# Recommendation tower on one core: later gathers for the second batch tile, and xk of layer 0 selected by TensorE in the first

**Trace summary.** The page is one execution under the profiler, slowest core; times in us unless marked ns, Lnnn a source line. Parts: engine busy times, 40 slices in busy tenths (PEclk is TensorE's granted clock), DMA queues, the critical chain, the costliest instruction groups (busy, mean ns, idle before and its releaser), DMA issues. The chain is left out here.

```text
span 639.6 us, 9217 instructions
## 1 busy us (share of the span) xinstructions
PE 597.1 (93%) x3394; PEld 217.3 (34%) x3394; DVE 580.6 (91%) x541; ACT 353.1 (55%) x550; POOL 502.2 (79%) x360
## 2 busy tenths in 40 slices
PE   4866999999999699999999999989999999999998
PEld 4631322222342134423343224323342234322444
DVE  6913999899999799999999999989999999979993
ACT  0113484646755467545765666636755666656751
POOL 6774569599888888898888888897888896658770
PEclk9978899999999899999999999999999999999999
DMA  5289998990399908992499728992599728990000
GB/s 126 68 161 224 228 208 200 237 244 8 42 239 217 217 9 175 235 236 66 76 243 220 177 25 181 220 229 66 93 232 208 183 28 223 200 246 7 1 2 1
DMA packets 89040, 95.96 MB, mean 150 GB/s; under 512 B 59830, under 2 KB 67795, under 8 KB 88995
## 3 DMA queue, kind: packets, MB, share of 16 engines
q1 hardware_dynamic: 78594, 91.23, 65.0%
q0 software_dynamic: 7552, 1.95, 3.1%
q10 hardware_dynamic: 2848, 2.18, 1.1%
HBM read 91.92 MB, written 3.94 MB: 150 GB/s over the span
## 5 line engine op out<-in xcount | busy, mean ns | idle before, releaser
L934 DVE TENSOR_TENSOR z<-xk,x0rep 128x1024 f32<-128x1024 f32 x460 | 525.7, 1210 | 43.3 <-DMA x0rep<-x_rows 26.8
L650 PE MATMUL acc<-z,w_sb 128*64 128x512 f32 x1840 | 439.7, 602 | 23.6 <-DVE z L934 21.1
L482 POOL TENSOR_TENSOR z_pool<-x0rep,xk_copy 128x1024 f32<-128x1024 f32 x116 | 275.6, 2378 | 58.9 <-PE acc L650 30.1
L429 POOL DMA_INDIRECT emb<-tbl,idx x236 | 225.9, 957 | 62.1 <-issue 55.4
L650 PEld LDWEIGHTS acc<-z,w_sb 128*64 128x64 f32 x1840 | 124.6, 137 | 305.2 <-issue 159.6
L761 ACT ACTIVATE xk<-xk_copy 32x1024 f32<-32x1024 f32 x128 | 130.5, 1019 | 98.0 <-DVE z L934 96.8
L650 PE MATMUL acc<-z_pool,w_sb 128*64 128x512 f32 x464 | 119.5, 593 | 0.0
L772 ACT ACTIVATE xk_copy<-acc 64x512 f32<-64x512 f32 x128 | 75.2, 588 | 2.4 <-PE acc L650 1.2
L754 ACT ACTIVATE xk<-lay 128x1024 f32<-128x1024 f32 x16 | 16.4, 1028 | 86.5 <-DVE z L934 58.9
L650 PEld LDWEIGHTS acc<-z_pool,w_sb 128*64 128x64 f32 x464 | 32.8, 137 | 63.5 <-issue 61.1
L733 ACT ACTIVATE xk<-xk_copy 128x1024 f32<-128x1024 f32 x31 | 31.8, 1026 | 9.6 <-DVE z L934 9.2
(11 more groups left out here) (54 smaller groups left out, 123.5 us busy)
## 6 DMA issues: line engine op xcount, KB each, us to landing
x0rep<-x_rows SPq DMA_DIRECT2D x128, 512.0 KB, 18.0
lay<-x_rows SPq DMA_DIRECT2D x32, 512.0 KB, 11.3
emb<-tbl,idx POOLq DMA_INDIRECT x236
squares<-x_rows SPq DMA_DIRECT2D x16, 128.0 KB, 13.6
x_rows<-emb SPq DMA_DIRECT2D x7, 256.0 KB, 4.8
x_rows<-emb SPq DMA_DIRECT2D x9, 128.0 KB, 6.0
w_wrap<-w ACTq DMA_DIRECT2D x4, 128.0 KB, 6.4
w_sb<-w ACTq DMA_DIRECT2D x8, 64.0 KB
```

The costliest lines, as they stand in the source:

```text
L429: pool.indirect_dma_start(out=emb[:, i % 2, m, :], out_offset=None, in_=tables[m], in_offset=bass.IndirectOffsetOnAxis(ap=idx[:, i, m:m + ...
L482: pool.tensor_mul(z_pool[:, (count - 1) % POOL_RING, :], x0rep[:, g % X0_GROUPS, slot, :], xk_copy[:, side, :]).then_inc(z_pool_ready, 1)
L650: mm = pe.matmul(bank[c * H:(c + 1) * H, :], w[:, tile, :], src[:, c * COLS:(c + 1) * COLS], start=(k == 0), stop=last)
L934: dve.tensor_mul(z[:, (count - 1) % RING, :], xk[:, bank, :], src).then_inc(z_ready, 1)
```

**Old kernel.**

| | before |
|---|---|
| median of 3 runs | 637.13 us |
| lowest and highest | 635.71, 638.64 us |
| profiled execution, own time | 641.48 us |
| its span | 639.6 us |
| TensorE busy | 597.1 us (93%) |
| VectorE busy | 580.6 us (91%) |
| GpSimd busy | 502.2 us (79%) |
| ScalarE busy | 353.1 us (55%) |
| mean granted clock of TensorE | 0.984 |

**Computes.**

```python
e = jnp.stack([tbl_m[ids[:, m]] for m in range(32)], axis=1)      # (1024, 32, 16)
xk = x0 = e
for W in (W0, W1, W2):                                            # (32, 32 or 64, 64)
    xk = relu(einsum('bmd,bhd,mhk->bkd', x0, xk, W))
    outs.append(sum(xk, axis=2))
h = concatenate([outs..., dense_ctx], axis=1)                     # (1024, 208)
h = maximum(h @ W_top1 + b_top1, 0); h = maximum(h @ W_top2 + b_top2, 0)
y = h @ W_top3
```

**Modification.** The second tile's gathers start only after all picks are done. Eight are issued at once; each of the other sixteen waits for a step count of TensorE, and they are placed between GpSimd's products of phases 1 and 3, as SPREAD says. In the first tile, lay isn't loaded and ScalarE doesn't copy it: the 48 rows of a side go to squares, and TensorE multiplies them with a 0/1 matrix for each layout, into xk. ScalarE squares the rows afterwards. The first side's rows are loaded ahead of its x0rep, the second side's behind the first side's slot 3.

```diff
+AT_ONCE = 8
+SPREAD = {1: (6, 1, 5), 3: (1, 4, 4, 5)}
+SELECTED = ((0, 0, A), (0, 0, Bs))
+SELECT_AT = 8
...
+                rows = X_ROWS if (i, 0, side) in SELECTED else M
+                sp.dma_start(squares[0:rows, side, :],
+                             bass.AP(x0_rows, columns(i, side), [[PITCH, rows], [1, WIDE]])).then_inc(rows_in[side], 16)
...
-                load_lay(i, side, 0)
+                if not selected:
+                    load_lay(i, side, 0)
...
+                    if slot == 3 and (i, side) == (0, A) and (0, 0, Bs) in SELECTED:
+                        load_rows(0, Bs)
...
             pool.wait_ge(idx_in, 16)
-            for m in GATHERED[1]:
+            pool.wait_ge(picked, len(PICKS))
+            for m in GATHERED[1][:AT_ONCE]:
                 gather(1, m, gathered[1])
...
+                if j == 1:
+                    pool.wait_ge(step_done, 1 + 2 * GATHERED[1][AT_ONCE:].index(m))
                 gather(j, m, gathered[j % 2])
...
+                spread_late = GATHERED[1][AT_ONCE:]
+                if n in SPREAD:
+                    here = sum(SPREAD[1])
+                    early = [(2, m) for m in range(EARLY // 2)]
+                    later = [(1, m) for m in spread_late[:here]] if n == 1 else [(1, m) for m in spread_late[here:]] + early
...
-                    more = -(-len(later) * (c + 1) // len(mine))
+                    more = sum(SPREAD[n][:c + 1]) if n in SPREAD else -(-len(later) * (c + 1) // len(mine))
...
+                for j, m in later[done:]:
+                    gather_later(j, m)
...
+            def select_rows(n, layout):
+                i, _, side = PHASES[n]
+                pe.wait_ge(rows_in[side], 16 * (i + 1))
+                for c in range(BLOCKS):
+                    for half in range(2):
+                        op = pe.matmul(xk[halves[half], layout, c * COLS:(c + 1) * COLS], select[:, layout, halves[half]],
+                                       squares[:, side, c * COLS:(c + 1) * COLS], start=True, stop=True)
+                op.then_inc(xk_ready[layout], 1)
...
             keep_busy(4, top)
+            pe.wait_ge(constants, 3)
+            pe.wait_ge(matched, 4 * len(PICKS))
+            for layout in range(len(E_SHIFT)):
+                select_rows(0, layout)
...
+                if n and PHASES[n] in SELECTED:
+                    pe.wait_ge(z_ready, last_use(n - 1, 1))
+                    select_rows(n, 1)
                 for k, (who, tile, _, _) in enumerate(STEPS[n]):
+                    if k == SELECT_AT and PHASES[n + 1:n + 2] and PHASES[n + 1] in SELECTED:
+                        pe.wait_ge(z_ready, last_use(n, 0))
+                        select_rows(n + 1, 0)
...
+            def square_selected(n):
+                for turn in range(TURNS):
+                    act.wait_ge(xk_ready[turn], n + 1)
+                i, _, side = PHASES[n]
+                square(i, side)
...
                 if n == 1:
+                    square_selected(n - 1)
                     fill_first_at_once(n)
...
                 if n != 1:
                     fill_first(n)
+                if n == NUMBER[0, 0, Bs] + 1:
+                    square_selected(n - 1)
```

More of the change, by code:

```diff
@@ L199, in build @@
         picked_sb = sb("picked_sb", [P, 2, P])
+        select = sb("select", [P, len(E_SHIFT), P])
         layer_out = sb("layer_out", [P, OUTS, COLS])
@@ L294, in build, with lays_before @@
         block = stack.enter_context(nc.Block())
+        def lays_before(i, side):
+            return sum((j, 0, side) not in SELECTED for j in range(i + 1))
         def copied_before(n):
@@ L348, in load_rows @@
                     sp.wait_ge(cleared, 1)
-                sp.dma_start(squares[0:M, side, :],
-                             bass.AP(x0_rows, columns(i, side), [[PITCH, M], [1, WIDE]])).then_inc(rows_in[side], 16)
+                rows = X_ROWS if (i, 0, side) in SELECTED else M
+                sp.dma_start(squares[0:rows, side, :],
+                             bass.AP(x0_rows, columns(i, side), [[PITCH, rows], [1, WIDE]])).then_inc(rows_in[side], 16)
             def load_x0(i, side, slot):
@@ L363, in load_side @@
                     sp.wait_ge(step_done, STEP_ENDS[NUMBER[i - 1, 0, side]])
-                if i > 0:
+                selected = (i, 0, side) in SELECTED
+                if i > 0 or (selected and side == A):
                     load_rows(i, side)
-                load_lay(i, side, 0)
+                if not selected:
+                    load_lay(i, side, 0)
                 for slot in range(SLOTS):
@@ L375, in load_side @@
                     load_x0(i, side, slot)
-                    if slot == 1:
+                    if slot == 1 and not selected:
                         load_lay(i, side, 1)
-                    if slot == 2 and i == 0:
+                    if slot == 2 and i == 0 and not selected:
                         load_rows(i, side)
+                    if slot == 3 and (i, side) == (0, A) and (0, 0, Bs) in SELECTED:
+                        load_rows(0, Bs)
             sp.wait_ge(gathered_first[0], 16 * len(FIRST_GATHERS[0]))
@@ L440, in _ @@
                       allow_small_or_imprecise_dtypes=True).then_inc(counted, 1)
+            for n, first in enumerate(E_SHIFT):
+                pool.iota(select[:, n, :].rearrange("p (g e) -> p g e", e=PER_GROUP), [[2, GROUPS], [2, PER_GROUP]],
+                          base=first, channel_multiplier=-1, allow_small_or_imprecise_dtypes=True).then_inc(counted, 1)
             pool.wait_ge(idx_first_in, 16)
@@ L462, in _ @@
                     continue
-                if layer == 1:
+                spread_late = GATHERED[1][AT_ONCE:]
[3 more added lines that the diff above has]
+                    later = [(1, m) for m in spread_late[:here]] if n == 1 else [(1, m) for m in spread_late[here:]] + early
+                elif layer == 1:
                     later = [(i + 1, m) for m in range(EARLY, M)] if 1 <= i < NT - 1 else []
@@ L466, in _ @@
                     later = [(i + 2, m) for m in range(EARLY)] if i < NT - 2 else []
-                later = later[side * len(later) // 2:(side + 1) * len(later) // 2]
+                if n not in SPREAD:
+                    later = later[side * len(later) // 2:(side + 1) * len(later) // 2]
                 mine = [k for k, step in enumerate(STEPS[n]) if step[0] == "pool"]
@@ L719, in square @@
                 act.activation(of_side, of_side, ACT.Square).then_inc(squares_ready, 1)
+            def square_selected(n):
[3 more added lines that the diff above has]
+                square(i, side)
             def fill_first(n):
+                if PHASES[n] in SELECTED:
+                    return
                 i, layer, side = PHASES[n]
@@ L727, in fill_first @@
                 if layer == 0:
-                    act.wait_ge(lay_in[side][0], 16 * (i + 1))
+                    act.wait_ge(lay_in[side][0], 16 * lays_before(i, side))
                     src = lay[:, side, 0, :]
@@ L748, in fill_second @@
                     act.wait_ge(z_ready, last_use(n - 1, 1))
-                if n == 0:
-                    act.wait_ge(matched, 4 * len(PICKS))
                 if layer == 0:
-                    act.wait_ge(lay_in[side][1], 16 * (i + 1))
+                    act.wait_ge(lay_in[side][1], 16 * lays_before(i, side))
                     act.activation(xk[:, 1, :], lay[:, side, 1, :], ACT.Copy).then_inc(xk_ready[1], 1)
@@ L877, in _ @@
             dve.memset(squares[:], 0.0).then_inc(cleared, 1)
-            dve.wait_ge(counted, len(line_of) + 2)
-            for it in (ident_f, spread_d):
+            dve.wait_ge(counted, len(line_of) + 2 + len(E_SHIFT))
+            for it in (ident_f, spread_d, select):
                 dve.tensor_single_scalar(it[:], it[:], 0.0, ALU.is_equal).then_inc(constants, 1)
```

**Predicted.** The prediction saw TensorE busy 93% and VectorE 91% of the span, with transfers bounding the opening. It summed 637.1 + 6.6 (late last product) - 1.0 (later recovery) = 642.7 us, predicting 642.5 us, range 635.5 to 647.5.

**Outcome.** New time over old: 1.0198, so slower.

| | before | changed |
|---|---|---|
| median of 10 runs | 636.28 us | 648.16 us |
| lowest and highest | 634.43, 641.85 us | 645.83, 655.14 us |
| profiled execution, own time | 641.48 us | 646.17 us |
| its span | 639.6 us | 644.3 us |
| TensorE busy | 597.1 us (93%) | 602.9 us (94%) |

The changed kernel is slower: the ratio is 1.0198, with a 95% interval of 1.0154 to 1.0242.

What follows compares the result with a forecast made beforehand.

Steps and rivals of the forecast that it cites:

- The opening gains about 3 us at the start of layer 1: Opening: without four 512 KB lay loads, and with TensorE selecting xk, layer 1 starts some 3 us earlier.
- 1.5 us of it is left when layer 2 begins: Start of side A's layer 2: perhaps 1.5 us remains; the second selection and late GpSimd products take the rest.
- The queue of 14 gathers and 8 products takes 36.0 us: GpSimd from side A's layer 2 through the next phase: 14 x 1.24 + 8 x 2.33 = 36.0 us.
- The last product comes 6.6 us late: GpSimd's last product of the phase after side A's layer 2 comes at 122.4 us, against 115.83 needed: 6.6 us late.
- VectorE's ring doesn't hide it: VectorE's ring of six cannot hide the lateness, because the next layer 2 needs this phase's accumulator copied; no separate size.
- Later stretches give back 1 us: After that phase, later stretches may recover a microsecond, entered in the sum as -1.0 us.
- The strongest way to the other side: Opening's whole 4 us gain carries past layer 1, gather waits fall in GpSimd's idle time: about 634 us; faster by over 0.5%: 0.16.

**Why the prediction had the direction and cause, and too small a size.**

The main cause of the loss is GpSimd's order of work. The change puts fourteen gathers, where six stood, between the start of the first tile's layer 2 on side A and the last product that GpSimd owes the next phase, and lets some of them wait for TensorE's steps. In the trace no product overlaps or overtakes a gather, so the products come late; TensorE waited 8.5 us for them at four places, and that next phase ended 9.8 us later than before. With the selection kept and the gathers issued as before, the kernel took 633.2 us, and with the order of the gathers alone it took 645.5 us, against 636 to 638 us for the kernel before.

- **The opening gains about 3 us at the start of layer 1.** The two traces agree: 59.95 instead of 62.77 us, with the selection starting at 46.23 us behind the filler and taking 1.72 us for each later layout, as forecast. That the selection makes the gain they don't show: with the gathers' order changed and no selection, the first accumulator was copied 2.6 us earlier than before, against 2.8 us in the changed kernel.
- **1.5 us of it is left when layer 2 begins.** Wrong, and the first part of the missing size. TensorE began that phase's first step at 87.1 us in both kernels. On the way it now had two selections of 1.72 us each, and waited 0.3 us for a product of GpSimd and 1.0 us for the squares, a wait that the prediction didn't have; before, it had waited 1.1 us for VectorE there. With the selection kept and the gathers as before it began 2.4 us earlier than either, but that execution was 1.6 us ahead of the changed kernel's in the opening already.
- **The queue of 14 gathers and 8 products takes 36.0 us.** Right: it ran from 88.44 to 124.55 us, 36.1 us. A gather holds GpSimd for 0.94 us with 0.30 us ahead of it. The Trainium skill, "Perfetto Trace Analysis", section on the SWDGE (GPSIMD) DMA instruction, says that the profiled interval of such a DMA is the time in which GpSimd's processors write its descriptors, and ends before the data has moved. The trace agrees with the second half: the second tile's last gather ended at 95.84 us, and the store that waits for its rows was issued at 97.29 us. No run here shows the descriptors.
- **The last product comes 6.6 us late.** This is the step that failed, a term of the sum too small. It was 9.8 us when TensorE took it. The head start of 1.5 us was not there, the first gather left about 0.5 us behind the step that released it, and TensorE took the last product 1.1 us after it was finished, because over the last five products TensorE needs 2.58 us from one to the next (three steps of 0.86 us), and GpSimd makes one in 2.33 us. 6.6 + 2.0 + 1.1 is 9.7 us.
- **VectorE's ring doesn't hide it.** Right: VectorE stopped on full buffers for 7.7 us and then 5.4 us more for the copied accumulator.
- **Later stretches give back 1 us.** Not borne out, a second term that was off. The medians differ by 11.9 us, 2.1 more than the 9.8 of this stretch. In the profiled pair the distance shrinks to 4.7 us by the end, but VectorE waited 8.6 us for x0rep after 110 us in that execution of the kernel before, which was 5.2 us above its median, and 4.6 us in that of the changed kernel. One trace of each cannot say where the last 2 us of the medians arise; that stays open. Counted from its own start, a median of three runs of 637.1 us, the sum forecast 5.6 us more, and 11.9 us more were measured.

The strongest way to the other side was a gain in the opening carried through, with 634 us. The selection with the gathers left alone takes that time (633.2 us), and the gathers' order is what prevents it. The two parts don't add: the selection gains 0.75% alone and the order of gathers costs 1.1% alone, but together they cost 2.0%. Why, no trace shows. In that of the changed kernel the accumulator of side B's layer 1 was copied 0.9 us earlier than in that of the gathers' order alone, so the difference of their medians does not arise in this stretch of the traces. Seen is only that the changed kernel's lead from the opening was gone when layer 2 of side A began.

Waits and places both count. Without the waits for steps the kernel took 643.0 us: the products came 4.4 to 4.9 us earlier, but five gathers still stood ahead of the next phase's first product, and TensorE waited 4.0 us there. With only the last five gathers moved behind the next phase's products it took 647.0 us, although that phase ended 3.3 us earlier: the third tile's loads left only 0.6 us earlier, and VectorE and ScalarE then waited for them. That these waits ate the gain is read from one trace, not tested. With both edits it took 639.0 us, 0.4% more than the kernel before, and TensorE's wait for GpSimd in this stretch fell to 0.7 us.

**What to carry to other kernels.**

Count a helper engine's queue between two points that its consumer fixes, and compare its length with the lead that it has: here eight more gathers of 1.24 us, and a queue that started about 4 us later because its first gather waited for the consumer and a product now stood behind it, met a lead of 5.6 us. A gather that waits for a step of the consumer blocks every product behind it, so such waits belong where nothing urgent follows. Before moving such work later, look at what its data feeds: the stretch may be repaired and time lost again one tile on, as the traces here suggest.

**What the runs showed of the hardware that was not expected.**

After its idle times TensorE ran slower for a while. In the changed kernel three steps took 4.44 us after a wait of 3.19 us, where four took 3.60 us before it. The granted clock was 0.67 from 99.5 to 103 us, a mean between its two levels (0.50 is 1.2 GHz, 1.00 is 2.4 GHz), and had been 1.00 from 92.0 to 96.3 us. It cost nothing there, since GpSimd's next product came later still. It did cost time in three other kernels:

- With the order of the gathers alone, and in the changed kernel without the waits for steps, a wait of 4.0 us stood ahead of five products that GpSimd then made without a gap. The clock was 0.50 for the next 5.1 us, and TensorE took the last of the five 13.1 and 13.2 us after the first, against 10.4 us in the changed kernel, where the wait had been 2.3 us and the clock stayed at 1.00.
- With five gathers moved behind the next phase's products, five steps took 6.0 us instead of 4.3 us after a wait of 1.92 us, at a clock of 0.64 for most of them, and no wait for GpSimd followed that would have hidden it.

So a helper that comes late can cost more than the wait itself.

The opening differs between the traces: in the eight kernels' traces the first accumulator was copied at 60.8 to 65.5 us, and the kernel that was latest there was the one that differs from the changed kernel (62.4 us) only in the gathers' waits for steps, with a granted clock of 0.78 instead of 0.93 in the first 46 us. A gain of a few microseconds in the opening can't be read from a single trace.
